# Moving the split of the score maxima from POOL to DVE in a transformer block on one core

### What does this kernel compute?

```python
h = ada_rms(x, time_emb, ln1_w, ln1_tw)          # x: 8 x 128 x 256
q, k = rope(h @ Wq.T), rope(h @ Wk.T)            # 8 heads of 32, one kv head
v = h @ Wv.T
scores = einsum('bkgsd,bktd->bkgst', q, k) / sqrt(32)
ctx = einsum('bkgst,bktd->bkgsd', softmax(scores), v)
x = x + ctx @ Wo.T
h = ada_rms(x, time_emb, ln2_w, ln2_tw)
return x + (silu(h @ Wg.T) * (h @ Wu.T)) @ Wd.T  # INTER = 1024
```

### What was edited?

The helper `cut_top` leaves POOL's program and enters DVE's, with the same two operations and the same semaphores. DVE calls it straight behind `maxima` of the same batch, for all eight batches. POOL's other work keeps its order.

```diff
+            def cut_top(b):                       # DVE
+                if b == 0:
+                    dve.wait_ge(topz_ready, 1)
+                dve.wait_ge(top_ready, b + 1)
+                if b >= 2:
+                    dve.wait_ge(tt_done, b - 1)
+                ve.tensor_copy(top_cut[:, b % 2, :, 0:KT], top[:, b % 2, :, :]).then_inc(tophi_ready, 1)
+                dve.wait_ge(tophi_ready, b + 1)
+                ve.tensor_tensor(top_cut[:, b % 2, :, KT:2 * KT], top[:, b % 2, :, :], top_cut[:, b % 2, :, 0:KT].bitcast(F32),
+                                 ALU.subtract).then_inc(topcut_ready, 1)
...
             maxima(0)
+            cut_top(0)
             scale_turn(2)
             rotate(2)
             for s in range(B):
...
                 if s + 1 < B:
                     maxima(s + 1)
+                    cut_top(s + 1)
...
-            def cut_top(b):                       # POOL: the same two operations on gp
...
             scale_x(2)
-            pool.wait_ge(topz_ready, 1)
             add_squares(2)
-            cut_top(0)
             add_squares(3)
             cut_norm(2)
             chunk = 1
             for s in range(B - 1):
...
-                cut_top(s + 1)
                 if s == 0:
                     rest_wqkv()
                     scale_x(3)
```

More of the change, by code:

```diff
@@ L876, in scale_x @@
                                  gain1[:, :, 2 * p:2 * p + 2].unsqueeze(3).to_broadcast([P, KT, 2, S]), ALU.mult).then_inc(norm_late_ready, 1)
-            def cut_top(b):
[L879 to L885, removed]
             def rest_weight(n):
```

### Where does the old version spend its time?

The page is one execution under the profiler, slowest core; times in us unless marked ns, Lnnn a source line. Parts: engine busy times, 40 slices in busy tenths (PEclk is TensorE's granted clock), DMA queues, the critical chain, the costliest instruction groups (busy, mean ns, idle before and its releaser), DMA issues.

```text
span 122.2 us, 2238 instructions
## 1 busy us (share of the span) xinstructions
PE 115.4 (94%) x828; PEld 90.0 (74%) x828; DVE 76.6 (63%) x157; ACT 58.4 (48%) x113; POOL 48.6 (40%) x68
## 2 busy tenths in 40 slices
PE   6978999999999898999999699999999999999991
PEld 6966686877778545888888488888788888888870
DVE  2879976878984728399900877764366453255281
ACT  4396676787778759994133688310111101110100
POOL 1033779696676682999999700000000000000000
PEclk9999999999999999999999999999999999999999
DMA  3899990000000000000000000000400000000004
GB/s 56 235 305 387 390 372 28 3 5 0 3 5 0 5 0 3 0 0 5 0 0 0 0 0 0 0 0 5 172 0 0 0 0 0 0 3 0 0 5 172
DMA packets 5211, 6.59 MB, mean 54 GB/s; under 512 B 720, under 2 KB 3152, under 8 KB 5200
## 3 DMA queue, kind: packets, MB, share of 16 engines
q1 hardware_dynamic: 5056, 6.44, 15.6%
q10 hardware_dynamic: 144, 0.00, 0.1%
HBM read 5.40 MB, written 1.05 MB: 53 GB/s over the span
## 4 chain that ended last, share of the span: by engine, by line
PE 65%; POOL 19%; DVE 5%; ACT 4%; issue 4%; POOLq 1%; DVEq 0%; ACTq 0%
POOL w_l L889 10%; PE r_banks L234 8%; PE r_banks L233 8%; PE r_banks L232 8%; PE x_bank L232 6%; PE x_bank L234 6%; PE x_bank L233 6%; PE r_banks L314 4%; PE r_banks L245 3%; PE y_bank L297 3%; POOL square L926 2%; POOL h_l L910 2%; PE x_bank L286 2%; PE r_banks L329 2%; POOL h L920 2%
## 5 line engine op out<-in xcount | busy, mean ns | idle before, releaser
L775 DVE TENSOR_TENSOR act<-r_banks,gate 128x512 f32<-128x512 f32 x16 | 11.0, 688 | 25.5 <-PE r_banks L234 22.7
L592 ACT ACTIVATE gate<-r_banks 128x512 f32<-128x512 f32 x16 | 9.3, 596 | 31.7 <-PE r_banks L234 25.2
L234 PE MATMUL r_banks<-h_h,w_l 128*128 128x512 f32 x60 | 23.9, 398 | 0.0
L232 PE MATMUL r_banks<-h_h,w_h 128*128 128x512 f32 x60 | 23.7, 394 | 0.0
L233 PE MATMUL r_banks<-h_l,w_h 128*128 128x512 f32 x60 | 23.6, 394 | 0.0
L889 POOL TENSOR_TENSOR w_l<-w_s,w_h 128x512 fp32r<-128x512 f32 x12 | 16.5, 1398 | 2.8 <-DVE h_l L766 2.8
L779 DVE TENSOR_TENSOR act_l<-act,act_h 128x512 fp32r<-128x512 f32 x16 | 13.4, 841 | 0.5
L233 PEld LDWEIGHTS r_banks<-h_l,w_h 128*128 128x128 f32 x60 | 11.3, 188 | 2.9
L234 PEld LDWEIGHTS r_banks<-h_h,w_l 128*128 128x128 f32 x60 | 11.3, 188 | 2.7
L232 PEld LDWEIGHTS r_banks<-h_h,w_h 128*128 128x128 f32 x60 | 11.3, 188 | 2.7
L234 PE MATMUL x_bank<-act_h,w_l 128*128 128x512 f32 x30 | 11.9, 398 | 0.0
(11 more groups left out here) (153 smaller groups left out, 214.7 us busy)
## 6 DMA issues: line engine op xcount, KB each, us to landing
w_s<-in_weights SPq DMA_DIRECT2D x13, 256.0 KB, 6.4
x<-in_x_t SPq DMA_DIRECT2D x3, 256.0 KB, 5.3
out_t<-x SPq DMA_DIRECT2D x3, 256.0 KB, 2.3
tw_s<-in_tw SPq DMA_DIRECT2D x2, 256.0 KB, 3.9
wqkv_s<-in_wqkv SPq DMA_DIRECT2D x1, 320.0 KB, 4.6
x<-in_x_t SPq DMA_DIRECT2D x2, 128.0 KB, 2.6
out_t<-x SPq DMA_DIRECT2D x2, 128.0 KB, 1.9
ident<-in_consts SPq DMA_DIRECT2D x1, 64.0 KB, 4.6
```

The lines of the kernel that those rows point to most:

```text
L232: pe.matmul(dst, wh, xh, start=first, stop=False)
L234: return pe.matmul(dst, wl, xh, start=False, stop=last)
L592: nc.scalar.activation(gate[:, n % 2, :], r_banks[:, n % 2, :], ACT.Silu).then_inc(g_free, 1)
L775: ve.tensor_tensor(act[:, n % 2, :], r_banks[:, 2 + n % 2, :], gate[:, n % 2, :], ALU.mult).then_inc(u_free, 1)
```

### How fast was the old version?

| what | before |
|---|---|
| median of 3 runs | 123.85 us |
| profiled execution, its time / its span | 123.96 / 122.2 us |
| PE busy | 115.4 us (94%) |
| DVE busy | 76.6 us (63%) |
| ACT busy | 58.4 us (48%) |
| POOL busy | 48.6 us (40%) |
| attention loop, first to last `top_cut` transpose by PE (L321) | 15.2 to 43.9 us |
| the two POOL splits of `top`, 8 batches | 190 and 204 ns each (medians) |

### Faster or slower?

The edit cost 0.85% of the run time.

The kernel after takes 124.9 us (median of 13 runs, 124.48 to 125.94) where the kernel before, run beside it, takes 124.01 us (123.49 to 124.68). The ratio is 1.0085, 95% interval 1.0067 to 1.0104: slower by about 1.05 us (0.0085 x 124.01); the two medians are 0.89 us apart.

A forecast was written before the change was run, and what follows sets the result against it. PE was taken to set the pace in the attention loop and run nearly continuously behind it. Batch 1's 1.5, less 0.25, plus 0.2 gave about 1.4 us; less 0.15 for pauses, the forecast was 125.1 us, range 123.6 to 125.8.

The forecast's parts named there:

- DVE held twice in batch 1: Attention loop, batch 1: POOL's QKV weights rest holds DVE's copy until about 19.0, its next scaling the subtraction until about 20.2.
- that delay: Batch 1: split ready about 20.2 instead of 18.72, about 1.5 us later, and PE waits all of it.
- 0.25 us back at batch 2: Batch 2 of the attention loop: its split no longer holds PE, giving back about 0.25 us.
- batch 7 to cost 0.2 us: Batch 7 of the attention loop: the split meets the gain of the second norm and costs about 0.2 us.
- batches 3 to 6 go free or find slack: Attention loop, batches 3 to 6: the splits find POOL idle, or have slack; no cost in the sum.
- 0.15 us off its sum: Deduction of 0.15 us from the sum of about 1.4 us, for pauses that absorb some of the delay.
- the forecast of 1.25 us: Whole kernel: the sum of about 1.4 us less 0.15 us, giving a predicted time of 125.1 us.
- Its ceiling for a gain: Attention loop: PE waits for the split maxima 1.4 us in all, in four waits, the most that could be gained.
- other inputs arrive just behind: Attention loop: reason given why not all of PE's 1.4 us of waiting can be had; no separate size.
- The 0.35 us that it named for this case: Case that nothing on DVE is held: the earlier splits give a time of about 123.5 us.
- The way to the other side: Batch 1: small copy not held, or DVE keeps its turn for the subtraction; loses only 0.4 us, about 124.0 us total.

### Why the prediction held, and where its terms were off

The main cause: when POOL made the splits, its program waited for the maxima, and that wait also kept POOL quiet while they were ready. With the splits on DVE, POOL runs on, and in batch 1 two of its operations (the rest of the QKV weights, then a scaling of x) hold up the split: DVE's copy takes 0.74 us and its subtraction 0.96 us, where each takes 0.17 us alone. PE waits for the result, and from batch 0 to batch 1 its transposes stand 4.79 us apart instead of 3.56. Given back to POOL as bare waits, with the splits still on DVE, the quiet brings the time to 123.67 us (0.9969 of the kernel before); with all those waits but the one of batch 1 it is 125.1 us (1.0074), beside 124.9 us (1.0085) for the change itself.

This bears out what the Trainium skill says in "SBUF — State Buffer", section "Who interferes with whom": a DVE instruction with two SBUF inputs contends with a GpSimd (POOL) instruction that reads SBUF, a copy or cast can take the shared ports too, if its operands meet certain conditions, and the one that comes second waits until the first is done. The trace agrees: the subtraction ended 0.02 us behind POOL's scaling (20.58 and 20.56), and even a copy of 8 columns was held.

Point by point:

- The prediction had DVE held twice in batch 1, the copy by the first POOL operation and the subtraction by the second, because POOL gets in between the two. That was right, and each hold is there separately. In kernels whose POOL waits for the splits of all other batches, batch 0 to 1 took 4.04 us with the first hold alone (the scaling put behind the split), 3.52 us without any, and 4.84 us with both. So the first costs about 0.52 us and the second about 0.80 us.
- It sized that delay at about 1.5 us. Measured: 1.23 us. It had let POOL's two operations and DVE's copy follow each other one by one. In the trace POOL's second operation starts 1.50 us behind the first (18.01, 19.51), before the copy's record ends at 19.59: the copy costs POOL nothing, and the hold ends sooner.
- It expected 0.25 us back at batch 2. Measured: 0.25 us there, as PE's transpose no longer waits for the split (0.35 us of its weight load's wait before), and 0.05 us more from batch 2 to 3, as the transpose of batch 2, without a wait ahead of it, takes 0.28 us instead of 0.33.
- It expected batch 7 to cost 0.2 us. Measured: the transpose of batch 7 comes 0.35 us later (the copy took 0.98 us behind the scaling for the second norm), but 0.24 us are regained by the first gate matmul, which leaves 0.11 us. The exponential of batch 7 on ACT stands behind the root of the second norm there, and started when that ended (46.97 us), so part of the wait was hidden.
- It let batches 3 to 6 go free or find slack. That was right: 13.27 us from batch 3 to 6 both before and after. In batch 6 the copy is held for 0.63 us, but PE is still in the output projection.
- It took 0.15 us off its sum of about 1.4 us for pauses that absorb some of the delay, with no row behind them. No such pause shows; the terms themselves were too large, and measured they add to 1.23 - 0.30 + 0.11 = 1.04 us. That the forecast of 1.25 us came as near to the measured 1.05 us as it did is in part luck: the 0.15 us hid some of the excess.
- Its ceiling for a gain, PE's four waits of 1.4 us, was far above what could be had, and it gave as the reason that other inputs arrive just behind. The runs show another: with all splits free on DVE, PE still waits 1.0 us for the splits themselves, and the loop gains the other 0.4 us (32.15 to 31.76 us from the transpose of batch 0 to the first gate matmul). The 0.35 us that it named for this case was right in size.

The way to the other side that it named, a copy that is not held or a DVE that keeps its turn, did not come about. What it would have given was nearly made by hand: with POOL waiting for every split, but for batch 1 only behind its first operation, so that the copy alone is held, the kernel took 124.32 us (1.0011 of the kernel before, 0.9986 to 1.0036).

### What carries over to other kernels?

A wait for data can have a second effect: it keeps POOL still while DVE works in SBUF. When work moves from POOL to DVE, look up what POOL will run in that moment, and if the moved work is urgent, leave POOL's wait where it was. Of a chain of short DVE operations each link can be held anew, by the next POOL operation in line, as the copy (0.74 us) and the subtraction (0.96 us) were here.

### What did the runs show of the hardware?

An operation of 8 columns costs about the same on both engines when it is free: 0.17 us each for copy and subtraction on DVE, medians of 0.19 and 0.20 us on POOL. The move itself was therefore worth little (0.39 us of the loop with POOL kept quiet); the loss came from what POOL ran beside it.

Not every DVE operation is held. The maxima, which read PSUM, took 1.29 us in batch 1 of the kernel after, with POOL busy beside them throughout, and the same 1.29 us in batch 2 of the kernel in which POOL waits for all splits but that of batch 1, with POOL idle throughout. What was held, the copy, the subtraction and the scaling of the rotation table, takes its inputs from SBUF alone.

Which operation is caught can turn on a tenth of a microsecond. In batch 1 of the kernel after, POOL's scaling started 0.11 us ahead of DVE's subtraction, which took 0.96 us. With POOL waiting for batch 1 alone, the subtraction of batch 2 started 0.02 us ahead of POOL's next operation and took 0.17 us, and the table scaling behind it took 1.45 us instead of 0.35.
